# A two-layer graph network on one Trainium2 core: gates of layer 1 by TensorE, window sums carried in PSUM, and a setup in which VectorE only normalizes and sorts

## The diff under test

*Setup, DVE.* `norm(1)` waits for x alone (`x_in`). `h_parts` are split directly behind it, with no copy to `table_sb` and no wait for `col_table`. `split_low` is gone. A low part of `w1_near` is made (L1125 of the new file), and the small work for the carry below is added. The split of `w1_far` moves behind the first turn of the sort.

*Setup, PE and ACT.* h is no longer transposed as a whole: `turn_column` multiplies its high and its low part by the identity into the upper and lower 64 partitions of one bank, so that `h_T` is 128 x 128 in f32r. `project(t)` multiplies it by the high and by the low weights (each stacked twice), `copy_high` writes the rounded result, `project_rest(t)` computes the same sum again and subtracts that rounded result in PSUM by a matmul with minus the identity (`less`), and `copy_low` on ACT writes what is left. The table row goes out in three DMAs (512, 256 and 772 floats per partition) instead of one. ACT's DMAs for `split_table` and for one copy of `sums0` come behind the last tile; `row_table`, `col_table` and the second copy move to the branch that is not taken.

*Layer 1.* PE transposes the features (`turn_feat`), ACT copies them, PE multiplies by a 128 x 4 matrix that holds both gate vectors for two tiles (`dot_product`), ACT applies the sigmoid into `gates_quad`; the features run two blocks ahead and the gates one. The PSUM bank starts a new quad with the old quad's sum shifted by a one-hot matmul (`carry_hot`), so rows shared by two windows are complete in the later one, and ACT writes `window_sum` with a plain DMA from its own queue; POOL has no `add_window`.

```diff
+            dve.wait_ge(x_in, 16)
+            norm(1)
+            nc.vector.tensor_copy(h_parts[0].bitcast(F32R), centered[:, :, :]).then_inc(parts_split, 1)
+            dve.wait_ge(parts_split, 1)
+            nc.vector.tensor_tensor(h_parts[1], centered[:, :, :], h_parts[0], ALU.subtract).then_inc(parts_split, 1)
             dve.wait_ge(loaded, 16 * LOADS)
-            norm(1)
-            link(nc.vector.tensor_copy(table_sb[:, :, 0:D], centered[:, :, :]))
             link(nc.vector.tensor_copy(table_sb[:, :, D:D + 1], pos_sb[:, :].unsqueeze(2)))
+            dve.wait_ge(near_high_ready, 1)
+            nc.vector.tensor_tensor(near_parts[1], w1_near[:, :], near_parts[0].bitcast(F32), ALU.subtract).then_inc(near_low_ready, 1)
...
-                    if split < NT:
-                        split_low(split)
-                        split += 1
...
+            def project(t):
                 pe.wait_ge(h_T_ready, t + 1)
                 for k, n in enumerate((B, HID - B)):
                     wait(pe, low_ready, 2 * (t - 2) + k + 1)
-                    nc.tensor.matmul(project_bank(t, k)[:, 0:n], h_T[t % 2][:, :], w1_near[:, k * B:k * B + n],
-                                     start=True, stop=True).then_inc(projected, 1)
+                    o = project_bank(t, k)[:, 0:n]
+                    nc.tensor.matmul(o, h_T[t % 2][:, :], near_parts[0][:, k * B:k * B + n], start=True, stop=False)
+                    nc.tensor.matmul(o, h_T[t % 2][:, :], near_parts[1][:, k * B:k * B + n], start=False,
+                                     stop=True).then_inc(projected, 1)
+
+            def project_rest(t):
+
+                for k, n in enumerate((B, HID - B)):
+                    pe.wait_ge(high_ready, 2 * t + k + 1)
+                    o = project_bank(t, k)[:, 0:n]
+                    nc.tensor.matmul(o, h_T[t % 2][:, :], near_parts[0][:, k * B:k * B + n], start=True, stop=False)
+                    nc.tensor.matmul(o, h_T[t % 2][:, :], near_parts[1][:, k * B:k * B + n], start=False, stop=False)
+                    nc.tensor.matmul(o, less[:, :], high_row[t % 2][k], start=False,
+                                     stop=True).then_inc(high_taken, 1)
...
+            project(0)
+            for t in range(NT):
+                if t + 1 < NT:
+                    project(t + 1)
+                project_rest(t)
+                if t + 2 < NT:
+                    turn_column(t + 2)
+            pe.wait_ge(low_ready, 2 * NT)
...
             for t in range(NT):
-                j = t % 2
-                for k, n in enumerate((B, HID - B)):
-                    act.wait_ge(projected, 2 * t + k + 1)
-                    if t >= 2:
-                        act.wait_ge(row_out[j], 16 * (t // 2))
-                    nc.scalar.activation(table_row[j][:, 0, k * B:k * B + n], project_bank(t, k)[:, 0:n],
-                                         ACT.Copy).then_inc(high_ready, 1)
+                copy_low(t)
                 if t + 2 < NT:
                     copy_column(t + 2)
+                if t + 1 < NT:
+                    copy_high(t + 1)
+            act.wait_ge(parts_split, 2)
+            act.wait_ge(step, STEPS_TABLE0)
+            act.dma_start(nodes(split_table)[:, :, 0:D], h_parts[0]).then_inc(tables_split, 16)
+            act.dma_start(nodes(split_table)[:, :, D:2 * D + 1], table_sb[:, :, :]).then_inc(tables_split, 16)
+            act.wait_ge(zeros_set, 1)
+            zero_sums0(0, zeroed)
...
             def edges1_windows(b, quad, m):
                 gather1_windows(b, quad, m)
-                if m == 2 and not first_four(b):
-                    add_window(quad - 1)
...
             def edges1_windows(b, quad, m):
-                edge_gates(b, quad, m)
+                if m == 0 and not first_four(b):
+                    match_carry(quad)
...
             def edges1_windows(b, quad, m):
+                if not is_after(b, NB - 2):
+                    turn_feat(b + 2, quad + (m + 2) // 4, (m + 2) % 4)
+                if not is_after(b, NB - 1):
+                    dot_product(b + 1, (m + 1) % 4)
                 pe.wait_ge(terms1_step, 4 * b + 4)
                 pe.wait_ge(hot_ready, b + 1)
...
+                        nc.tensor.matmul(ps_beta[0][0:WIN, 0:W1], carry_hot, window_sum[:, :], start=True, stop=False)
```

More of the change, by code:

```diff
@@ L161, in gnn @@
         ends_hot = [sb(f"ends_hot{j}", [P, B], F32R) for j in range(2)]
+        high_row = [[ends_parts[j][:, :], ends_hot[j][:, 0:HID - B]] for j in range(2)]
+        near_parts = [window[j][:, 0:HID] for j in range(2)]
         dst_rows_sb = [sb(f"dst_rows_sb{j}", [P, T, P], I32) for j in range(2)]
@@ L427, in _ @@
             sp.dma_start(review_w_sb[:, :], review_w).then_inc(loaded, 16)
-            sp.dma_start(w1_near[:, :], w1[0:D, :]).then_inc(loaded, 16)
+            for a in range(2):
+                sp.dma_start(w1_near[a * D:(a + 1) * D, :], w1[0:D, :]).then_inc(loaded, 16)
             sp.dma_start(dst_all_sb, dst_all).then_inc(loaded, 16)
@@ L998, in copy_window @@
             def copy_window(quad):
+                first = window_start(act, 4 * quad)
                 act.wait_ge(summed1_done, 4 * quad + 4)
@@ L1325, in _ @@
                     at = sort_pass(at, 1 << i, run, turned=inward and i == k - RUN_BITS - 1)
-            assert at == 0 and split == NT and TURNS[-1][2:] == (at, sorted_by[0])
+            assert at == 0 and TURNS[-1][2:] == (at, sorted_by[0])
             dve.wait_ge(sort_step, sorted_by[0])
@@ L1700, in turn_column @@
                 wait(pe, h_T_ready, t - 1)
-                nc.tensor.transpose(column_bank(t)[0:D, 0:P], centered[:, t, :], ident[:, :]).then_inc(h_turned, 1)
-            pe.wait_ge(step, STEPS_TABLE0 - 2)
-            pe.wait_ge(w_low_ready, 2)
-            for t in range(NT):
-                if t == 0:
-                    turn_column(0)
-                if t < NT - 1:
-                    turn_column(t + 1)
+                for a in range(2):
+                    last = nc.tensor.matmul(column_bank(t)[a * D:(a + 1) * D, 0:P], h_parts[a][:, t, :], ident[:, :],
+                                            start=True, stop=True)
+                last.then_inc(h_turned, 1)
+            def project(t):
                 pe.wait_ge(h_T_ready, t + 1)
```

239 lines of the change are left out of this document (162 added, 77 removed).

## The computation

```python
h = relu(layernorm(x))
# layer 0, four heads, the edge list is (src, dst) and sums go to src
e = concat(h[src], h[dst])                       # 128 values
g1 = lrelu(e @ gate_w1[h].T); alpha = lrelu(g1 @ gate_w2[h].T)
a = node_vec[dst] * exp(alpha)
m1 = lrelu(e @ msg_w1[h].T);  beta = lrelu(m1 @ msg_w2[h].T)
x = x + mean_h segment_sum(a / rowsum(a) * beta, src)
# layer 1, sums go to dst
h = relu(layernorm(x))
pa = sigmoid(edge_attr @ prob_w.T); ra = sigmoid(edge_attr @ score_w.T)
m = (h[src] * pa + (edge_attr @ review_w.T) * (ra * edge_weight)) * node_vec1[src]
x = x + segment_sum(m, dst) * node_vec1_n2
```

## Baseline

| | us |
|---|---|
| median of 3 runs | 6324.81 (6324.25 to 6328.99) |
| profiled execution, its own time | 6326.56 |
| its span, first to last instruction | 6324.7 |
| PE busy | 4246.7 (67%) |
| DVE busy | 4716.3 (75%) |
| ACT busy | 2535.8 (40%) |
| POOL busy | 3821.0 (60%) |

### Profiler output for the unedited kernel

How to read it: one execution, slowest core, us unless ns; L and a number is a source line. 1 busy time by engine, 2 the same in 40 slices (tenths; PEclk the granted TensorE clock), 3 DMA queues, 4 the chain that set the end, 5 groups by cost and what they waited for, 6 DMA issues and landing times.

```text
span 6324.7 us, 117890 instructions
## 1 busy us (share of the span) xinstructions
PE 4246.7 (67%) x24069; PEld 2660.1 (42%) x24069; DVE 4716.3 (75%) x10127; ACT 2535.8 (40%) x6054; POOL 3821.0 (60%) x3799
## 2 busy tenths in 40 slices
PE   3611899999999999999999994333333333333334
PEld 1211455555555555555555552233333333333333
DVE  6987789989889889898899888555555555555554
ACT  1200677777777777777777773000000000000000
POOL 0300566666666666666666662677777777777774
PEclk9955899999999999999999997555555555555555
DMA  8400333333333333333333333222222222222222
GB/s 246 164 0 24 78 79 79 79 79 79 79 79 79 79 79 79 79 79 79 79 79 79 79 79 77 52 50 50 50 50 50 50 49 50 50 50 50 51 50 59
DMA packets 485530, 452.11 MB, mean 71 GB/s; under 512 B 281672, under 2 KB 372041, under 8 KB 483593
## 3 DMA queue, kind: packets, MB, share of 16 engines
q0 software_dynamic: 137360, 180.87, 15.3%
q1 hardware_dynamic: 321118, 246.02, 13.5%
q10 hardware_dynamic: 27008, 24.74, 1.5%
HBM read 363.66 MB, written 87.55 MB: 71 GB/s over the span
## 4 chain that ended last, share of the span: by engine, by line
PE 42%; POOL 21%; issue 17%; DVE 13%; ACT 3%; DMA 3%; POOLq 1%; SPq 0%; DVEq 0%; ACTq 0%
POOL ends L749 11%; POOL work L749 10%; PE ps_hidden L1569 8%; PE ps_beta L1621 8%; PE ps_hidden L1570 7%; PE ps_beta L1629 7%; DVE work L1288 6%; PE ps_alpha L1603 4%; DVE work L1159 3%; PE ps_sum L1640 3%; ACT beta_scaled L865 3%; PE ps_T L1558 3%; PE ps_alpha L1612 1%; POOL sums L761 1%; DVE parts L1250 1%
## 5 line engine op out<-in xcount | busy, mean ns | idle before, releaser
L1769 PE MATMUL ps_beta<-work,equal 128*128 128x128 f32 x3232 | 834.1, 440 | 1558.4 <-DVE work L1493 1558.4
L652 POOL DMA_INDIRECT ends<-split_table,src_sb x808 | 776.3, 961 | 1270.1 <-issue 1263.6
L1769 PEld LDWEIGHTS ps_beta<-work,equal 128*128 128x128 f32 x3232 | 719.4, 328 | 1673.3 <-issue 1534.6
L1159 DVE TENSOR_TENSOR work<-work,ps_hidden 128x512 f32<-128x512 f32 x1616 | 1103.9, 683 | 19.5 <-ACT work L813 6.8
L1569 PE MATMUL ps_hidden<-ends_parts,w_high 128*128 128x512 f32 x2424 | 1066.5, 440 | 51.3 <-DVE work L1159 48.6
L749 POOL DMA_INDIRECT work<-src_table,src_sb x808 | 842.0, 1042 | 336.6 <-issue 245.3
L652 POOL DMA_INDIRECT ends<-split_table,gather_sb x808 | 810.9, 1004 | 325.1 <-issue 245.1
L749 POOL DMA_INDIRECT ends<-src_table,gather_sb x808 | 847.6, 1049 | 245.6 <-issue 244.7
L813 ACT ACTIVATE work<-ps_hidden 128x512 f32<-128x512 f32 x1616 | 960.1, 601 | 52.0 <-issue 16.2
L1570 PE MATMUL ps_hidden<-ends_hot,window 128*128 128x512 f32 x2424 | 955.7, 394 | 0.0
L993 ACT ACTIVATE gates<-dots 128x8 f32<-128x8 f32 x404 | 84.2, 208 | 2124.6 <-DVE dots L1474 2124.6
(11 more groups left out here) (156 smaller groups left out, 6477.7 us busy)
## 6 DMA issues: line engine op xcount, KB each, us to landing
window<-window_table SPq DMA_DIRECT2D x808, 96.2 KB
dst_rows_sb<-by_src SPq DMA_DIRECT2D x404, 128.0 KB
window_table<-parts SPq DMA_DIRECT2D x50, 770.0 KB, 3.3
ends<-in_edge_attr SPq DMA_DIRECT2D x202, 128.0 KB
key_rows<-in_edge_attr SPq DMA_DIRECT2D x202, 128.0 KB
sums<-key_rows POOLq DMA_DIRECT2D x404, 32.6 KB
sums<-parts ACTq DMA_DIRECT2D x10, 1305.0 KB, 15.1
ends<-split_table,src_sb POOLq DMA_INDIRECT x808
```

Source lines behind the costliest of these rows:

```text
L652: pool.indirect_dma_start(out=ends[m][:, t, :], out_offset=None, in_=split_table, in_offset=bass.IndirectOffsetOnAxis(ap=src_windows[m][:, ...
L1159: nc.vector.tensor_tensor(hidden[k][:, :], scaled[k % NL][:, :], ps_hidden[k % NL][:, :], ALU.max).then_inc(hidden_ready, 1)
L1769: last = nc.tensor.matmul(ps_beta[0][0:WIN, 0:W1], hot[m % 2][:, t, :].bitcast(F32), terms1_windows[m][:, t, :], start=(m == 0 and t == 0) ...
```

## Expected

POOL's queue was taken to bound layer 1, and DVE the setup up to the first sort turn. Savings of 85 (setup), 103 (adds) and 45 (gathers), 233 us, gave 6092 us; range 6040 to 6180.

## Measured

Change in run time: -3.6%.

Median **6102.13 us** over 8 runs (6095.08 to 6106.11), against 6326.07 us over 8 runs of the kernel before (6324.25 to 6329.37); the ratio is 0.9644, 95% interval 0.9633 to 0.9655. The profiled execution of the changed kernel took 6102.78 us (span 6100.7), 224 us less than that of before. The forecast was 6092, the range 6040 to 6180.

What follows compares the result with a forecast made beforehand.

Steps and rivals of the forecast that it cites:

- The setup on DVE: Setup before the first sort turn: DVE reaches it 90.5 us earlier; 85 taken, bounds 70 and 91.
- the second chain: Setup, PE and ACT: 49 tiles end at 194 us, then 20.1 us of ACT's DMAs, just covering DVE's gain.
- Clock: Window table in the setup: TensorE likelier at 2.4 GHz, from 128-row f32r matmuls; 2.9 us per tile.
- Rival B: Window table: TensorE stays at 1.2 GHz, 4.2 us per tile; setup gains 40 us, total 6137; chance 0.20.
- ACT's DMA issues much over 20 us: Setup: sign of a wrong prediction, against 20.1 us taken for ACT's DMAs behind the tiles.
- The tail copies: Window table: POOL's tail copy takes up to 2.43 us by the trace row, under 0.9 by the skill's rule.
- rival C: Setup and layer 1: DVE keeps GpSimd from reading SBUF; slower, 6347 us; chance 0.05 slower, 0.03 same, 0.06 in all.
- The adds: Layer 1: 101 window adds of 1.019 us leave POOL's queue, 103 us.
- The gathers' relief: Layer 1: fewer two-SBUF-input DVE instructions shorten 1616 gathers; 45 us taken, bounds 0 and 166.
- two fifths of the 0.105: Layer 1: two of five two-SBUF-input DVE instructions go, so each gather loses 0.042 us, 68 us for 1616.
- PE, ACT and the gates' new way: Layer 1: features run two blocks ahead, gates one, so nothing waits on the work moved to PE and ACT.
- rival D: Layer 1: gates over PE and ACT hold it at its old length; only setup gains, 6240 us; chance 0.05.

Runs made afterwards that it cites:

- the wait for all loads: Changed kernel with the normalization waiting for all loads again instead of x alone: 6106.1 us.
- the 64-row kernel: Changed kernel with the window table's f32r projection matmuls reading 64 of 128 rows (output not the reference's): 6170.2 us.
- the kernel with the gates back: Changed kernel with layer 1's gate products and reductions on DVE again, PE's transposes and products out, the carry kept: 6136.3 us.

## Review

### Why the prediction was right, and the terms that were off

- **The setup on DVE: right, 87.3 us where 85 was taken of 90.5.** The start came 14.6 us earlier, not 15.1 (x landed at 7.4). The step behind this term, that everything DVE sheds ahead of the first turn comes out of the total while the second chain stays under cover, is borne out by the wait for all loads. From norm to the first pass the forecast's removals and additions, 14.6 - 2.1, and the 1.8 us of the far weights' split that moves behind the turn make 14.3 us; measured are 77.41 - 22.09 = 55.32 before and 48.46 - 7.44 = 41.02 now, 14.3 less. From there to the turn 58.4 us went, against 42.1 + 20.8 - 1.8 = 61.1; the 2.7 I did not trace.
- **Clock: right** in outcome and, by the 64-row kernel, in one part of its reason, the rows. Rival B would have been worse than priced: about 76 us later, not 48, since the slow tile takes 4.5 us and ACT's DMAs 34.
- **Two terms of the second chain were mis-sized, in opposite directions, and both lay under cover.** ACT's table DMAs took 32.0 us, not 20.1: the five zero DMAs alone 19.83, where half of the 11.01 of the earlier trace rows had been taken. But the slow tiles were one or two, not ten, so the chain ended at 176.6 and not at 194. 194 + 32 would have been 226 and would have cost some 5 us (226 and two copies of ACT are 227, against 222.05). That the turn was in time was luck of two errors; and "ACT's DMA issues much over 20 us", which the prediction names as a sign of being wrong, did come, at no cost.
- **The tail copies: the row was no bound.** Median 0.43, maximum 1.41 us, against 2.43 in the earlier trace rows; rival C is refuted, in both places. The Trainium skill ("SBUF — State Buffer", Who interferes with whom) has a DVE instruction with two SBUF inputs contend with a GpSimd one that reads SBUF. The copy of under 0.9 us that the prediction drew from it agrees with the median, not with the maximum; 2.8 per tile came, the whole 90.5 us did not. Why the copies became shorter next to denser passes was not tried.
- **The adds: right, 103,** with 12 beside them that the forecast had put to nobody: the gather behind an add, 1.06 instead of 0.94.
- **The gathers' relief: this is the term that failed,** 31 us (2283.1 - 2149.0 - 103) where 45 was taken, 12 of them those of the adds. The size says little: the same layer 1 gives 40 us on another occasion (2140.1) and 45 in the kernel that waits for all loads (2134.6). The mechanism is what failed. The two SBUF inputs were the right suspect; "two fifths of the 0.105", a share by number of instructions, was not how it works: what costs is that a gather starts inside one, and products added to DVE made the time 54 us shorter. Nearness to 45 is luck of the phase. The bounds 0 and 166 held it (from the changed kernel's mean to the bare 0.944 it is another 132).
- **PE, ACT and the gates' new way: right.** DVE never waited for a gate, nor POOL for a product; rival D is refuted.
- **Sum:** 87 + 103 + 31 and 2 at the end are 223, against 233: the gathers' 14 less, the setup's 2 and the end's 2 more.

Which of two such instructions is held goes by which began first: product 0.06 us ahead, the gather takes 1.18 us; gather first, it takes 0.944 and the product up to 0.07 us longer (the table above). The Trainium skill ("SBUF — State Buffer", Who interferes with whom) has issue order, not the shape of the operation, decide who blocks; the trace agrees, except that a product begun up to 0.04 us ahead still gives way. A product that begins inside a gather is not held to the gather's end, but 0.07 us at most.

### What to carry to other kernels

Where a queue of POOL gathers is the bound, look at what DVE runs at the moment each gather starts, not at how long it runs beside them: with one operand of each two-input DVE instruction in PSUM the collisions are gone whatever the phase (here 128 us of 6102, for one copy and two operands moved). Extra or removed DVE work shifts the phase and can move the time either way, so an experiment that adds work to price it must be read gather by gather, not by the total. An instruction taken off a bounding queue is worth its duration plus what it does to its neighbour.

### What the hardware showed that I had not expected

- A gather that starts inside a DVE instruction with two SBUF inputs ends 0.82 us after that instruction does; one that starts less than about 0.04 us into it, or ahead of it, takes its bare 0.944 us (688 and 814 gathers of one trace). The 0.04 us is no constant: in the kernel with the gates back 59 gathers that start 0.015 to 0.026 us into hot are held too, to 1.51 us. With one input in PSUM (462 gathers), or a reduction (322), there is no effect.
- The gather behind an accumulating DMA on POOL's queue takes 1.06 us instead of 0.94 (100 of 100). Whether a plain DMA there does the same was not tried.
- The time from a gather's end to DVE's first product differed with the occasion for the same kernel, 0.22 and 0.28 us (0.22 to 0.31 over the changed kernel and its variants), and moved layer 1 by up to 14 us.
- ACT's five zero DMAs took 19.8 us to issue behind the two `split_table` writes, ten of them 29.0; at the start of the kernel before ten took 11.0.
